# A row copy on ScalarE moved behind the w1 parts, and the lo parts of the k and v weights moved from GpSimd to VectorE

**Profile.** The page is one execution under the profiler, slowest core; times in us unless marked ns, Lnnn a source line. Parts: engine busy times, 40 slices in busy tenths (PEclk is TensorE's granted clock), DMA queues, the critical chain, the costliest instruction groups (busy, mean ns, idle before and its releaser), DMA issues. The chain is left out here.

```text
span 1876.9 us, 33554 instructions
## 1 busy us (share of the span) xinstructions
PE 1638.4 (87%) x10250; PEld 1297.7 (69%) x10251; DVE 1263.7 (67%) x2844; ACT 945.9 (50%) x2069; POOL 911.9 (49%) x1048
## 2 busy tenths in 40 slices
PE   5476639999969999999999999999999928999990
PEld 3376627777747777777777777777777717888870
DVE  5556846666657787887878878788887753344435
ACT  2244436666646666666666666666666622222210
POOL 2023344444336666676776766766767541222220
PEclk9787759999989999999999999999999968999995
DMA  6355124444452222222321222313222041222218
GB/s 234 87 136 107 51 93 155 166 148 160 148 169 79 74 85 74 79 85 86 93 88 55 96 82 91 105 54 96 85 82 74 22 159 62 69 71 67 73 56 271
DMA packets 115905, 190.83 MB, mean 102 GB/s; under 512 B 13313, under 2 KB 57473, under 8 KB 113473
## 3 DMA queue, kind: packets, MB, share of 16 engines
q1 hardware_dynamic: 104496, 167.29, 29.0%
q0 software_dynamic: 6480, 17.74, 2.5%
q10 hardware_dynamic: 4800, 4.20, 0.7%
HBM read 130.22 MB, written 58.89 MB: 101 GB/s over the span
## 5 line engine op out<-in xcount | busy, mean ns | idle before, releaser
L1871 POOL TENSOR_SCALAR xnT<-xnT,at_inverse_sums 128x512 f32<-128x512 f32 x512 | 346.9, 692 | 297.6 <-DVE at_inverse_sums L1738 296.7
L1522 PE MATMUL at_turned<-ident,xnT 128*128 128x128 f32 x2048 | 272.5, 274 | 2.6 <-POOL xnT L1871 1.9
L1522 PEld LDWEIGHTS at_turned<-ident,xnT 128*128 128x128 f32 x2048 | 236.4, 140 | 51.0 <-POOL xnT L1871 18.0
L1669 ACT ACTIVATE xnT<-at_scores_b,at_neg_max 128x512 f32<-128x512 f32 x256 | 176.7, 690 | 184.3 <-DVE at_neg_max L1744 182.7
L1744 DVE TENSOR_REDUCE at_neg_max<-at_scores_b 128x1 f32<-128x512 f32 x256 | 175.1, 684 | 21.0 <-PE at_scores_b L1514 19.1
L1669 ACT ACTIVATE xnT<-at_scores_a,at_neg_max 128x512 f32<-128x512 f32 x256 | 175.4, 685 | 0.1
L1744 DVE TENSOR_REDUCE at_neg_max<-at_scores_a 128x1 f32<-128x512 f32 x256 | 174.3, 681 | 0.2 <-PE at_scores_a L1514 0.2
L2387 POOL DMA_INDIRECT expert_result<-ex_y,ex_result_numbers x71 | 68.1, 959 | 215.7 <-DVE ex_result_numbers L2493 162.8
L1885 POOL TENSOR_TENSOR at_k_lo_twice<-at_k_raw,at_k_hi_twice 128x512 fp32r<-128x512 f32 x128 | 161.0, 1280 | 3.0 <-POOL rt_rows L2110 2.3
L2468 ACT ACTIVATE ex_hidden<-ex_h_psum 128x512 f32<-128x512 f32 x71 | 42.4, 597 | 206.0 <-PE ex_h_psum L2418 206.0
L1545 PE MATMUL at_out<-at_w,at_o_T 128*128 128x256 f32 x512 | 134.5, 385 | 8.6 <-DVE x_res L1759 7.9
(11 more groups left out here) (305 smaller groups left out, 3840.6 us busy)
## 6 DMA issues: line engine op xcount, KB each, us to landing
at_k_raw<-k_rows SPq DMA_DIRECT2D x256, 128.0 KB, 2.7
v_rows<-bn_v_out SPq DMA_DIRECT2D x32, 512.0 KB, 2.8
k_rows<-bn_k_out SPq DMA_DIRECT2D x32, 512.0 KB, 2.9
at_w_q<-wq_halves SPq DMA_DIRECT2D x64, 256.0 KB, 2.9
at_v<-v_rows SPq DMA_DIRECT2D x16, 1024.0 KB, 5.0
ex_rows<-expert_in SPq DMA_DIRECT2D x72, 128.5 KB, 2.0
gate_raw_weights<-M_rows SPq DMA_DIRECT2D x16, 512.0 KB, 6.3
x_res<-in_x SPq DMA_DIRECT2D x8, 512.0 KB, 5.2
```

The source lines that it names most:

```text
L1522: last = pe.transpose(tp[hd][:, j, :], pr[:, m, hd, j * P:(j + 1) * P], k.ident[:])
L1669: act.activation(pr[:, m, hd, :], bank[:], ACT.Exp, bias=nmax[:, m, hd:hd + 1], accum_out=sums[:, m, hd:hd + 1]).then_inc(exped, 1)
L1871: pool.tensor_scalar(pr[:, m, hd, :], pr[:, m, hd, :], rinv[:, m, hd:hd + 1], 1.0, ALU.mult, ALU.mult).then_inc(normed, 1)
```

**Old kernel.**

| what | us |
|---|---|
| device time, median of 3 runs (lowest to highest) | 1880.04 (1877.23 to 1882.49) |
| the profiled execution: its own time, and its span | 1878.68, 1876.9 |
| ScalarE's four hi parts of the k and v weights (L1266): start of the first, start of the last, of 1.04 to 1.06 each | 253.77, 256.62 |
| ScalarE's first hi part of the context (L1260): start, duration | 257.57, 1.04 |
| first products of the bitnet stage (L1187): start, duration | 259.60, 1.89 |
| ScalarE's row copy in the tail (L2253): start, duration, idle time before it | 1526.47, 1.06, 10.08 |
| logits of the last batch (L2220): start, duration | 1516.44, 3.58 |
| start of the experts' first matrix operation (L2405) | 1553.49 |
| granted clock: 245 to 270, 270 to 490, 1509 to 1553, 1553 to 1600 | 0.50, 0.99, 0.53, 0.93 |

**Reference program.**

```python
x = x + tanh(g_xattn[0]) * mlstm(layernorm(x), ctx, ...)
x = x + tanh(g_ffn[0]) * bitnet_ffn(layernorm(x), W1, b1, W2, b2)
# third step: k and v depend on ctx and Wkv alone
kvp = einsum('btm,em->bte', ctx, Wkv)
x = x + tanh(g_xattn[1]) * attention(layernorm(x) @ Wq.T, k, v) @ W0.T
# fourth step: top 2 of 8 experts for each row
top_logits, top_idx = top_k(layernorm(x) @ gate_w, 2)
h = silu(einsum('bsd,edf->ebsf', layernorm(x), w1))
x = x + tanh(g_ffn[1]) * sum_e(combine[e] * (h @ w2)[e])
```

**Change tried.** In the router stage, the row copy is issued behind all eight hi parts of w1 and not behind the fifth. In the bitnet stage, the four subtractions that make the lo parts of the k and v weights stand on VectorE, at the end of its work ahead of the first batch, and are gone from GpSimd, which goes from `q_round` straight to `context_lo`.

```diff
@@ bitnet_phase, VectorE
+                def weights_lo():
+                    for n, ((_, lo, raw), (_, hi, _)) in enumerate(zip(weight_parts(1), weight_parts(0))):
+                        dve.wait_ge(wc_hi, n + 1)
+                        dve.tensor_tensor(lo, raw, hi.bitcast(F32), ALU.subtract).then_inc(wc_lo, 1)
...
                     q_shift(0)
                     q_scale(0)
+                    weights_lo()
@@ bitnet_phase, GpSimd
-                def weights_lo():
-                    for n, ((_, lo, raw), (_, hi, _)) in enumerate(zip(weight_parts(1), weight_parts(0))):
-                        pool.wait_ge(wc_hi, n + 1)
-                        pool.tensor_tensor(lo, raw, hi.bitcast(F32), ALU.subtract).then_inc(wc_lo, 1)
...
                     q_round(0, True)
-                    weights_lo()
                     context_lo(0, 0)
@@ router_phase, ScalarE
                     act.activation(ro.w1_hi[:, e, :, :], w1_raw[:, e, :, :], ACT.Copy).then_inc(ro.w1_high, 1)
                     if e == 4:
                         copy_rows_T()
-                        act.wait_ge(rt.second_out, 16 * NT * L)
-                        act.activation(rt.rows[:, 1 - L % 2, :, 0:D], rt.rows[:, L % 2, :, 0:D], ACT.Copy).then_inc(rt.copied, 1)
+                act.wait_ge(rt.second_out, 16 * NT * L)
+                act.activation(rt.rows[:, 1 - L % 2, :, 0:D], rt.rows[:, L % 2, :, 0:D], ACT.Copy).then_inc(rt.copied, 1)
                 act.wait_ge(rt.step, RS * L + 4)
                 act.activation(rt.ex[:, 0, :], rt.ex[:, 0, :], ACT.Exp).then_inc(exd, 1)
```

**After the run.** The edit saved 0.61% of the run time.

| | before | after |
|---|---|---|
| device time, median of 5 runs (lowest to highest), us | 1880.02 (1877.23 to 1882.49) | 1868.19 (1867.66 to 1870.32) |
| ratio, 95% interval | | 0.9939 (0.9927 to 0.9950) |
| span of the profiled execution, us | 1876.9 | 1866.5 |

The predicted 1869.0 us lies 0.8 us from the measured median. The profiled executions differ by 10.4 us, and four stretches that add up to the span show where they do.

The account below looks back on a forecast made before the run. The prediction took both edits to act where TensorE stands still, so savings come off the end: 7 us in the tail plus 4 us in the bitnet stage, 11 us, giving 1869.0 us, 8 times in 10 between 1864.0 and 1875.0.

Parts of the forecast that it names:

- The tail's gain: Router stage: with the row copy moved, the last batch's first scatter comes at 1528.5 and not 1535.47, 7 us saved.
- The chain: Router stage: three hi parts done near 1520, VectorE runs on, row numbers ready near 1526; scatter then waits for the older one.
- the forecast's 1526: Router stage: the time in us near which the last batch's row numbers would be ready.
- The bitnet stage's gain: Start of the bitnet stage: first make_v starts near 265, behind context_lo ending near 264.6; 4 us saved.
- The picture of the two engines taking turns: Bitnet start: VectorE's subtractions and GpSimd's q_round and context_lo hinder each other, so their times are laid end to end.
- the sum: Bitnet start: from 254.9, VectorE's 4.9 us, rest of q_round about 2.5 and context_lo 2.34 end near 264.6.
- The slower side: Subtractions starve q_round, shifted work loses granted clock in long TensorE-bound stages, tail's gain lost: 1884; slower by over 0.3%: 0.03.

**Why the prediction came out right, and which steps did not.**

Times "after the stage's start" count from the stage's first instruction on VectorE (bitnet) or ScalarE (router). make_v is TensorE's block of products with the v weights, which needs the four lo parts (raw minus rounded) of the weights and context_lo, the first lo part of the context. q_round is GpSimd's rounding of the activations, four instructions and a fifth, for the stage's first products.

**The main cause.** Two stalls of the whole pipeline were shortened, and both come off the end. The larger one is in the router stage: ScalarE's row copy waited 10.1 us for a scatter to land, the sixth hi part (the rounded copy) of the experts' weights w1 stood behind it, and VectorE, which works in order, idled 9.1 us before the routing of the last batch. The smaller one is in the bitnet stage: TensorE waited 7.6 us for context_lo, which stood on GpSimd behind four subtractions of 2.35 us. With the copy alone moved, the kernel took 0.40% less (0.28 to 0.53), 7.5 of 1884.2 us. With the lo parts alone moved to VectorE it took 0.29% less (0.19 to 0.38), 5.5 us. Both together give 0.61% (0.50 to 0.73), 11.5 us of 1880. That each gain stands by itself was assumed in adding them, and is shown. That the forecast missed by only 0.8 us is luck in part. By stage the profiles show 8.3 and 5.0 us saved where 7 and 4 were forecast, and 2.8 us lost again in the code ahead of both, which no edit touched.

**The tail's gain, forecast at 7 us, was 8.3 us of router stage.** The chain was the one forecast: hi parts early, VectorE running on, row numbers ready 16.4 us after the stage's start, where the forecast's 1526 meant 16.9. The step that failed is the next one. The forecast had the older scatter (of the batch before) land later, because a sixth subtraction would hold its issue up, and the last batch's first scatter wait for that until 19.4 us. The issue did get longer, 7.05 us for 5.92, and the two DMAs behind it came 1.1 us later. But the landing came 17.0 us after the stage's start, and 17.3 before: the last of these DMAs took 3.2 us from issue to landing, and 4.6 before. The DMA engines, loading 4.2 MB of w2, were over 90% busy until about 14.5 us after the stage's start before the change, and 14.0 us with it; the issue of that last DMA began at 12.7 and at 13.8. With those loads held back it took 2.6 us. So what was lost in the issue was, for the most part, time that the scatter would have spent waiting at the DMA engines anyway; this is an inference from these three numbers, since the held-back loads also changed what ran later. The last batch's first scatter was issued at 17.8 us, and the landing was not what set it. GpSimd's renumbering of the rows, 0.20 us alone, stands between the two, and took 0.51 us with VectorE's eighth subtraction running. In four kernels with the copy moved the landing came between 16.4 and 17.2 us, and the renumbering ended at 17.5 in all of them, within 0.06 us of that subtraction's end. The forecast had no such wait.

**The bitnet stage's gain, forecast at 4 us, was 4.1 us at the first make_v** (23.55 us after the stage's start before, 19.42 after), and the stage with the attention behind it was 5.0 us shorter in the profile; two more kernels with the same bitnet code put that at 3.8 and 4.2. Where the 0.9 us beyond the first make_v came from in the first is open. The reason given, that VectorE's subtractions and GpSimd's work can't overlap, is shown: with the subtractions held until q_round was through, q_round's four instructions took 1.85 us and not 5.88, and context_lo and a subtraction that met took 3.00 and 3.37 us and not 2.34 and 1.22. Had the two engines not hindered each other, the first make_v would by estimate have stood only behind the first products where these ended before, at 261.5 and not at 269.1: 7.6 us, nearly twice the gain.

**The picture of the two engines taking turns was wrong in detail.** The forecast let them alternate. In the trace, the third and fourth small instruction of q_round took 2.49 us each where 0.475 is usual: each let two subtractions of VectorE pass before it got in. So the first part of q_round ended 14.7 us after the stage's start, with VectorE's last subtraction, and the first products began at 18.1 us, 4.0 later than before. The forecast had said only that they would come later, and had put the time on context_lo. That ended earlier than forecast, at 18.4 and not 19.1, and it was the products, at 19.4, that make_v stood behind. That the first make_v came where it was forecast, 19.4 for 19.5 us, is therefore luck in part: the path that the sum was made of had 0.7 us less in it, and another path ended last.

**What bounds the places now.** The first make_v stands behind the first products, not behind context_lo. The first scatter of the last batch stands behind VectorE's eighth subtraction, by way of the renumbering. Taking the w2 traffic away moved the landing from 17.0 to 16.4 us, and the scatter stayed at 17.82. Behind it stand eight scatters of about 1.3 us each, and 5 to 6 us until the experts' first load.

**The slower side** was forecast by a starved q_round and a lower granted clock later on. q_round was held up, by 4.0 us, and it cost no more than the sum already had in it. The granted clock was 0.98 over the bitnet and attention stages before and after. In the first 47 us of the experts stage it was 0.94 before and 0.92 after, but from there to the end took 323.4 and 323.5 us, so no more than 0.1 us was lost. The code ahead of the bitnet stage, the same in all, took times up to 4.6 us apart in the six profiled executions, which is larger than any error of the forecast.

**What to carry to other kernels.**

An engine works in order, so a wait for a slow event belongs behind everything that others need from that engine; look in the profile for an engine that idles because of a neighbour whose own wait is for something the work does not need. When work is moved from GpSimd to VectorE, count the two engines' work on tensors in SBUF as one queue wherever it could overlap: here 9.4 us off GpSimd became 4.9 us on VectorE and 4.0 us of hold-up, and only 4.1 us of gain. Look at what the second path to the same point does as well, since the products, not the part that was sped up, set the new start.

**What the runs showed of the hardware.**

GpSimd's tensor instructions of 0.475 us took 2.49 us while VectorE ran subtractions with both inputs in SBUF one behind the other: a waiting GpSimd did not get in at the next gap but at the one after. An instruction of 0.20 us took 1.07 us when it met one such subtraction from near its start. Met by a GpSimd instruction already running, it was VectorE that stood: 3.37 us for 1.22. The Trainium skill, page "SBUF — State Buffer", section "Who interferes with whom", states that a VectorE instruction with two SBUF inputs contends with a GpSimd instruction that reads SBUF, and that the order of issue decides which of the two blocks. On the contention the trace agrees; on the order only in part: GpSimd's third instruction stands in the trace from 258.01 us, during VectorE's first subtraction, but ended at 260.5, behind VectorE's second, which is there only from 259.03.

An indirect DMA's issue on GpSimd suffers in the same way. It takes 0.96 us alone, and took 5.92 us under five subtractions of VectorE and 7.05 us under six; the 7.05 us stayed with the w2 loads held back. Each time it ended 0.8 us behind the last subtraction. A single subtraction that began 0.4 us into an issue did not lengthen it (0.96 us). The same section of the Trainium skill, "Who interferes with whom", tells of a probe in which tensor_tensor did not stall DMA, and infers that it takes only the read interface where descriptor generation needs the write interface. Here the subtractions are tensor_tensor too, and the issue of an indirect DMA, which also reads its row numbers from SBUF, was stalled by a run of them; the measurement decides.
